# Two stores held back behind a weight load, and the last stage's split accumulation merged

### What is the reference?

```python
# S4: y = causal convolution of layernorm(x) along the 4096 axis with kernel K, + D * layernorm(x)
y = irfft(rfft(u, n=n) * rfft(K, n=n), n=n)[..., :L]
x = x + y + D[0] * u                      # u = layernorm(x)
# mixture: 64 experts of rank 16, the 16 best of each row
scores = xf @ Wr.T                        # xf = layernorm(x), 4096 -> 64
top_vals, top_idx = top_k(scores, 16); gates = softmax(top_vals)
h = einsum('nd,krd->nkr', xf, A)          # 4096 -> 64*16
out = einsum('nkr,kdr->nd', h * G[:, :, None], B)   # 1024 -> 4096
x = x + out * 2.0
```

### What does the change do?

Three edits. The stores of the last two quarters of slab 3, on both queues, also wait until all of the second half of `At_sb` has landed. The loads of the `X` slabs 1 to 3 all wait for all sixteen quarter stores (`256`); before, slab 2 waited for fourteen. In stage 3 the first four output blocks no longer run their `Bt_lo` half for all four in four PSUM banks before the `Bt_hi` half: all 16 blocks go through the common loop with two banks, and the first block waits for the loads of `Bt_hi` in the middle of its accumulation.

```diff
             if c % 2 == 1:
                 q = c // 2
                 P.wait("scalar", "v_xe", vxe_b + 8 * (q + 1))
+                if s == 3 and q >= 2:
+                    P.wait("scalar", "at2", 16 * 16)
                 P.dma("scalar", ... xsp_f <- U ..., "spf")
                 P.wait("gpsimd", "v_xe", vxe_b + 8 * (q + 1))
+                if s == 3 and q >= 2:
+                    P.wait("gpsimd", "at2", 16 * 16)
                 P.dma("gpsimd", ... xsp_b <- U ..., "spb")
...
-        need = 224 if s % 2 == 0 else 256
-        P.wait("sync", "spf", need)
-        P.wait("sync", "spb", need)
+        P.wait("sync", "spf", 256)
+        P.wait("sync", "spb", 256)
         if s >= 2:
             P.wait("sync", "t_h", 8 * (s - 1))
...
-        if s2 == 0:
-            for dd in range(4):
-                ...
-                for kb in range(4):
-                    matmul(psA[dd], Bt_lo[kb], h[kb], start=(kb == 0), stop=False)
-            for dd in range(4):
-                for kb in range(4, 8):
-                    if dd == 0:
-                        P.wait("tensor", "bhi", 16 * (kb - 3))
-                    matmul(psA[dd], Bt_hi[kb], h[kb], start=False, stop=(kb == 7))
-                ...
-        for dd in range(4 if s2 == 0 else 0, 16):
+        for dd in range(16):
             d = 16 * g + dd
             pb = dd % 2
+            if s2 == 0 and dd < 2:
+                P.wait("tensor", "v_ht", htl_after[-1] - 1 + dd)
             if s2 * 16 + dd >= 2:
                 P.wait("tensor", "v_y", P.count("v_y") - 1)
             for kb in range(8):
                 bt = Bt_lo if kb < 4 else Bt_hi
                 kbo = kb % 4
+                if s2 == 0 and dd == 0:
+                    if kb == 0:
+                        P.wait("tensor", "btl", 16 * 4)
+                    else:
+                        P.wait("tensor", "bhi", 16 * (kb - 4 + 1)) if kb >= 4 else None
                 matmul(psA[pb], bt[kbo], h[kb], start=(kb == 0), stop=(kb == 7))
```

More of the change, by code:

```diff
@@ L1051, in build_nc @@
         xf = XF[s2 % 2]
-        if s2 == 0:
-            for dd in range(4):
-                if dd < 2:
-                    P.wait("tensor", "v_ht", htl_after[-1] - 1 + dd)
-                if dd == 0:
-                    P.wait("tensor", "btl", 16 * 4)
-                for kb in range(4):
[L1059 to L1062, removed]
-            for dd in range(4):
-                for kb in range(4, 8):
-                    if dd == 0:
-                        P.wait("tensor", "bhi", 16 * (kb - 3))
[L1067 to L1076, removed]
-        for dd in range(4 if s2 == 0 else 0, 16):
+        for dd in range(16):
             d = 16 * g + dd
             pb = dd % 2
+            if s2 == 0 and dd < 2:
+                P.wait("tensor", "v_ht", htl_after[-1] - 1 + dd)
             if s2 * 16 + dd >= 2:
```

### What does the profiler show before the change?

One profiled execution on the slowest core, in us unless ns is written; L12 is line 12 of the kernel. 1 busy time (PEld: TensorE's weight loads), 2 busy tenths in 40 slices (PEclk: granted clock), 3 DMA queues, 4 the chain that ended last, 5 costly groups with the idle time before them and its releaser, 6 DMA issues.

```text
span 1481.6 us, 13265 instructions; the slowest of 8 cores (1462.0 to 1481.6 us)
## 1 busy us (share of the span) xinstructions
PE 999.2 (67%) x3837; PEld 397.4 (27%) x3837; DVE 454.8 (31%) x954; ACT 194.5 (13%) x402; POOL 178.7 (12%) x221
## 2 busy tenths in 40 slices
PE   1555347776775778245487688768769819988885
PEld 0133132222221222012133233323324304433332
DVE  2122116346364468004322222132220004333332
ACT  1300022433423322000100100010010000000000
POOL 6700000531612424000000000000000000000000
PEclk9855557878888989667588778778879959999998
DMA  7200008738738229985000200020033275767776
GB/s 138 114 0 0 7 5 307 250 93 276 235 124 245 86 86 232 181 204 177 1 0 0 114 0 1 0 114 0 0 58 57 84 179 199 244 236 263 259 239 227
DMA packets 25520, 186.59 MB, mean 126 GB/s; under 512 B 7592, under 2 KB 8361, under 8 KB 12522
## 3 DMA queue, kind: packets, MB, share of 16 engines
q1 hardware_dynamic: 9274, 84.52, 16.0%
q0 software_dynamic: 12720, 34.11, 13.6%
q10 hardware_dynamic: 3456, 67.11, 12.6%
HBM read 119.15 MB, written 83.89 MB: 137 GB/s over the span
## 4 chain that ended last, share of the span: by engine, by line
PE 38%; DMA 25%; DVE 11%; issue 9%; POOL 5%; another core or an unknown queue 5%; ACT 3%; DVEq 1%; ACTq 0%; POOLq 0%; SPq 0%
PE psA L979 15%; DMA XF<-xsp_f 11%; DMA xsp_b<-U 6%; PE psA L1085 4%; POOL sqs L272 3%; DMA Bt_hi<-bt_in 3%; PE ps L824 3%; DMA U<-u_in 2%; DVE sqs L818 2%; PE psX L871 2%; PE psA L711 2%; DVE cvt L727 1%; DMA y_out<-XF 1%; PE psS L688 1%
## 5 line engine op out<-in xcount | busy, mean ns | idle before, releaser
L979 PE MATMUL psA<-X,At_sb 128*128 128x512 bf16 x1024 | 254.8, 412 | 0.0
L1085 PE MATMUL psA<-htl_a,Bt_lo 128*128 128x512 bf16 x496 | 130.8, 387 | 22.4 <-DVE XF L1092 22.4
L979 PEld LDWEIGHTS psA<-X,At_sb 128*128 128x128 bf16 x1024 | 106.5, 105 | 140.4 <-issue 41.7
L272 POOL TENSOR_TENSOR sqs<-ubf 128x512 bf16<-128x512 bf16 x128 | 130.9, 1055 | 44.0 <-PE ps L277 30.3
L1092 DVE SCALAR_TENSOR_TENSOR XF<-psA,XF 128x512 f32<-128x512 f32 x124 | 85.3, 691 | 158.5 <-PE psA L1085 110.7
L1085 PE MATMUL psA<-htl_b,Bt_hi 128*128 128x512 bf16 x496 | 130.6, 387 | 0.0
L264 PE MATMUL ps<-ubf,sumw 128*128 128x512 bf16 x128 | 59.0, 461 | 64.9 <-ACT ubf L259 64.9
L711 PE MATMUL psA<-ln1w,cm_T 128*128 128x512 bf16 x320 | 95.3, 397 | 0.0
L732 DVE TENSOR_TENSOR U<-U,cvt 128x512 f32<-128x512 f32 x128 | 89.9, 702 | 13.7 <-DVE cvt L727 0.5
L259 ACT CAST ubf<-U 128x512 bf16<-128x512 f32 x128 | 73.6, 615 | 148.5 <-PE ps L264 44.7
L727 DVE TENSOR_TENSOR cvt<-psA,Rb 128x512 f32<-128x512 f32 x128 | 87.7, 685 | 9.7 <-PE psA L717 9.7
(11 more groups left out here) (233 smaller groups left out, 712.2 us busy)
## 6 DMA issues: line engine op xcount, KB each, us to landing
U<-u_in SPq DMA_DIRECT2D x16, 2048.0 KB, 8.3
xsp_f<-U ACTq DMA_DIRECT2D x16, 2048.0 KB, 11.3
XF<-xsp_f SPq DMA_DIRECT2D x32, 1024.0 KB, 5.8
y_out<-XF ACTq DMA_DIRECT2D x8, 4096.0 KB, 19.2
xsp_b<-U POOLq DMA_DIRECT2D x16, 1024.0 KB, 12.4
X<-xsp_b SPq DMA_DIRECT2D x3, 4096.0 KB, 12.6
At_sb<-at_in POOLq DMA_DIRECT2D x32, 256.0 KB, 51.6
X<-xsp_b SPq DMA_DIRECT2D x2, 2048.0 KB, 10.7
```

What stands on the lines that cost most here:

```text
L272: P.op("gpsimd", lambda e, b=b, q=q, w=w: e.tensor_mul(sqs.ap()[:, q * 512:(q + 1) * 512], UBF.ap()[:, w * 512:(w + 1) * 512], UBF.ap()[:, ...
L979: P.op("tensor", lambda e, kr=kr, db=db, pb=pb, xb=xb: e.matmul(psA.ap()[:, pb * 512:(pb + 1) * 512], At_sb.ap()[:, db * 1024 + kr * 128:d ...
L1085: P.op("tensor", lambda e, d=d, kbo=kbo, kb=kb, pb=pb, s1=s1, bt=bt: e.matmul(psA.ap()[:, pb * 512:(pb + 1) * 512], bt.ap()[:, kbo * DM + ...
```

### How long did it take before?

| what | us |
|---|---|
| median of 2 runs (1475.03 to 1483.62) | 1479.33 |
| the profiled execution's own time | 1483.28 |
| its span (core 6, the slowest of 1462.0 to 1481.6) | 1481.6 |
| busy: PE / DVE / ACT / POOL | 999.2 / 454.8 / 194.5 / 178.7 |
| mean granted TensorE clock by core | 0.801 to 0.812 |
| DMA share, 555 to 581 us / 581 to 614 / 614 to 641 / 641 to 670 | 0.99 / 1.03 / 1.07 / 0.82 |
| DMA share, 1173 to 1218 us / 1223 to 1272 | 0.85 / 0.55 |

### Did it help?

The changed kernel took 1473.43 us (median of 30 runs) against 1480.26 us (29 runs) for the kernel before.

What follows compares the result with a forecast made beforehand. Near 600 us the prediction took the kernel to be bound by its 16 DMA engines, all but saturated until At lands. Its sum was 1479.3 - 3 + 2.6, about 1479 us, range 1469 to 1490.

Steps and rivals of the forecast that it cites:

- At_sb was to land 13 us earlier: Before stage 2: two xsp_f stores, 6.7 us each, leave the load's saturated stretch, so At lands about 13 us earlier, near 628.
- ScalarE's halt, and with it the last convolution and the row sums, was to cost nothing: Last chunk of slab 3: convolution ends near 638 instead of 591.77, row sums bring PE to some 656, still ahead of X.
- The held stores were to give back most of the gain beside X's loads, so that 3 us remained: After At lands: X's loads share engines with 13 us of postponed stores, ending at 665 to 670; gain taken, 3 us.
- Twelve more products behind Bt_hi were to cost 2.6 us: Start of last stage: 25 products left after Bt_hi instead of 13; 12 more at about 0.22 us shift the end 2.6 us.
- The wait of the third X slab for 256 was to cost nothing: Third slab's load: waiting for 256 in place of 224 costs nothing, since it waits for t_h, which comes later.
- The slower rival, that At's own descriptors set its pace: At lands no earlier, last convolution and row sums move behind 641, X meets 13 us of stores: about 1492 us; chance unstated.

### Why was the prediction right, and which terms were off?

The cause of the gain: two 2 MB stores from ScalarE's queue to `xsp_f` were taken out of the load of `At_sb`, which fills the DMA engines by itself (a share of 1.07) and behind which the start of stage 2 waits. With the hold as the only edit the kernel took 1470.72 us against 1479.29 us, ratio 0.9954 [0.9938, 0.9971]; the whole change has 0.9955 [0.9943, 0.9968], 6.7 us. (The same hold on GpSimd's queue did nothing: GpSimd issued those stores after the landing in the kernel before as well.)

The mechanism was right and the range held the time, but the width of the range helped: the sum forecast almost no change, 3 us of gain less 2.6 us of loss, and 6.7 us of gain were measured.

- *At_sb was to land 13 us earlier.* Right in kind, a little small. It landed 15.5 us earlier (84.4 to 68.9 us after its first load, mean of 8 cores). The term took the mean of four stores over 126 us, 6.7 us each. The two that lay wholly in the saturated load took 25.2% of 60 us on core 6, 7.6 us each, 15.1 us together. The Trainium skill, page "DMA: Bandwidth & Descriptors", section "Issuing engines are not separate DMA queues", says that transfers issued by different engines end up on the same 16 DMA engines and interleave there. This trace agrees: GpSimd's queue took a share of 0.79 beside the stores and 1.07 without them.
- *ScalarE's halt, and with it the last convolution and the row sums, was to cost nothing.* Right. With the casts put ahead of the halt the kernel took 1473.11 us, ratio 0.9961, and stage 2 began 158.4 us after the first load of `At_sb` instead of 158.7: the second half of the scores waits for X either way.
- *The held stores were to give back most of the gain beside X's loads, so that 3 us remained.* This was too pessimistic, and it is the main reason why the forecast gain was too small. The sum itself was good: 24 us of old DMA work and 13 us of stores after the landing make 37 us, and the mean of the 8 cores is 36.8 us from the landing to the second half of the scores (38.0 on core 4, 627.35 to 665.31). By it 5 us remained. But the prediction then allowed up to 5 us more for the stores to `xsp_b`, which were in the 24 us already, and took 3 us. Of the 5.8 us that it missed, some 2 us come from this allowance, some 2 us from the landing, and 1.5 us from the loss behind it, 6.6 us where the sum had 8. The 6.6 us are 1.7 up to the first load of X, 4.5 up to the second and 0.4 after it; 15.5 us less this loss leave the 8.8 us by which stage 2 began earlier. With the stores held until X had landed the loss went too: stage 2 began at 152.4 us, and the kernel took 1466.35 us, ratio 0.9908 [0.9879, 0.9937].
- *Twelve more products behind Bt_hi were to cost 2.6 us.* As work on TensorE it was right: from the last part of `Bt_hi` to the first store of `y_out` it took 29.1 us instead of 26.9. Whether the end is shifted by as much stays open. With this edit alone the ratio was 1.0008 [0.9992, 1.0024], which holds both the full shift and none. The hold alone has the ratio of hold and merge together (0.9954 and 0.9955), while the medians, 1470.72 and 1473.43 us, lie 2.7 us apart. The lengths from that store to the end differ between the cores of one execution by more than this (221 to 237 us before).
- *The wait of the third X slab for 256 was to cost nothing.* Right: that load is issued 116.7 us after stage 2's first product, 116.6 us before.
- *The slower rival, that At's own descriptors set its pace.* It fell: the landing moved by about the engine time of the stores taken out (7.6 us each), 8.7 us for one and 15.5 us for two.

So 1479 us was 5.6 us over the 1473.43 us measured, mainly because the hold is worth 8.8 us at the start of stage 2 and not 3: with 8.8 in its place the sum gives 1473.1 us. The range of 1469 to 1490 us held the time.

### What carries over to other kernels?

Where a load that others wait for fills the DMA engines, look for transfers beside it that nobody waits for soon. Here each such store, though it came from another queue, delayed the load by about its own engine time. Take that time from the queue's share in the full stretch alone, not over a longer one. Holding a store back pays in full only if it is let go where no urgent transfer is delayed by it; released right at the landing, the two met the next urgent transfers and gave back 6.6 of 15.5 us. When such a shift is priced, count each transfer once: a busy share already holds the traffic that was there. And look up whether a store to be held is issued early at all: the ones on GpSimd's queue were not.

### What did the runs show that was not expected?

- The same two stores cost different amounts by place: 15.1 us of engine time and a delay of 15.5 us inside the load of `At_sb`; 11.3 us of engine time and a delay of 6.6 us beside the stores to `xsp_b` and X's loads, where the DMA share had been 0.46, 0.87 and 0.94; held until X had landed, no delay that the start of stage 2 shows.
- Holding one store gave nearly what holding two gave: the start of stage 2 moved 6.3 us and 8.8 us, and the ratios were 0.9953 [0.9935, 0.9971] and 0.9955 [0.9943, 0.9968], too wide to tell 2.5 us apart.
- What the held stores drew out was above all another store: the one of the second quarter to `xsp_b`, for whose landing GpSimd waited 12.6 us before (core 6) and 19.4 us after (core 4), and which the second load of X waits for.
